# Two attention layers on eight cores: value projection moved between the first two scores, another order between the layers, four mask tiles by the first queue

## The diff under test

The weights of layer 0's value projection get an input and a transfer of their own; its output weights and the value bias move to the third packed input. The value projection of the first four tiles is issued between the scores of step 0 and step 1 instead of behind those of step 1. The masks of key tiles 2 and 3 come as int32 by SyncE's queue, ahead of the value weights, instead of as bf16 by GpSimd's. VectorE's conversion of the bias masks of tiles 0 and 1 moves from step 12 to behind step 15. In the last step ScalarE takes the logarithm behind the second exponential. Between the layers `V1.0` moves ahead of the half scores, `Q1.1` behind `K1.2`, and the deviations and statistics change their order.

```diff
--- before.py
+++ after.py
@@ -46,22 +46,21 @@
 A_COLS = A_B + 5
-B_X, B_W, B_V = 0, HALF, HALF + 2 * P
-B_COLS = B_V + P
 C_W = 0
-C_ROWS = 5 * P
+C_V = 6 * P
+C_ROWS = 7 * P
 BO0, BO1, BV1, GAMMA, BETA = range(5)
...
 FILLS = (
-    [("K0.first", 6, "act"), ("Q0.0", 7, "dve"), ("K0.rest", 4, "act"), ("V0.0", 6, "act"), ("K0.1", 7, "dve"),
+    [("K0.first", 6, "act"), ("Q0.0", 7, "dve"), ("K0.rest", 4, "act"), ("V0.0", 7, "act"), ("K0.1", 7, "dve"),
      ("V0.1", 6, "act"), ("Q0.1", 6, "dve"), ("BO", 6, "dve")]
     + [("O0.0", 6, "dve"), ("O0.1", 4, "dve"), ("O0.2", 0, "dve"), ("T1.0", 6, "act"), ("O0.3", 3, "dve"), ("K1.0", 1, "act"),
-       ("Q1.0", 2, "act"), ("Q1.1", 6, "act")]
-    + [("T1.1", 5, "act"), ("T1.2", 7, "act"), ("K1.1", 4, "act"), ("T1.3", 7, "act"), ("K1.2", 5, "act"),
-       ("V1.0", 0, "dve"), ("V1.1", 7, "dve")]
+       ("Q1.0", 2, "act"), ("V1.0", 5, "dve")]
+    + [("T1.1", 7, "act"), ("T1.2", 4, "act"), ("T1.3", 6, "act"), ("K1.1", 7, "act"), ("K1.2", 4, "act"), ("Q1.1", 0, "act"),
+       ("V1.1", 7, "dve")]
 )
@@ -142,7 +141,8 @@
     pack_a = dram_in("pack_a", (P, A_COLS))
-    pack_b = dram_in("pack_b", (P, B_COLS))
+    pack_b = dram_in("pack_b", (P, HALF))
+    value_weights = dram_in("value_weights", (P, P))
     pack_c = dram_in("pack_c", (P, C_COLS))
@@ -162,9 +162,10 @@
         a_in = sb("a_in", [P, A_COLS])
-        b_in = sb("b_in", [P, B_COLS])
+        b_in = sb("b_in", [P, HALF])
+        w_v0 = sb("w_v0", [P, P])
         c_in = sb("c_in", [P, C_COLS])
-        adj_int = sb("adj_int", [P, 2, HALF], I32)
+        adj_int = sb("adj_int", [P, 4, HALF], I32)
         clip_mask = sb("clip_mask", [P, T * N], BF16)
@@ -200,11 +201,11 @@
 
-        x_t = [a_in[:, A_X:A_X + HALF], b_in[:, B_X:B_X + HALF]]
+        x_t = [a_in[:, A_X:A_X + HALF], b_in[:, :]]
         b_col = {w: a_in[:, A_B + i:A_B + i + 1] for i, w in enumerate(("Q0", "K0", "Q1", "K1", "K1m"))}
         w_t = {"K0": a_in[:, A_W:A_W + P], "Q0": a_in[:, A_W + P:A_W + 2 * P],
-               "V0": b_in[:, B_W:B_W + P], "O0": b_in[:, B_W + P:B_W + 2 * P]}
-        w_t.update({w: c_in[:, C_W + i * P:C_W + (i + 1) * P] for i, w in enumerate(("Q1", "K1", "K1m", "V1", "O1"))})
+               "V0": w_v0[:, :]}
+        w_t.update({w: c_in[:, C_W + i * P:C_W + (i + 1) * P] for i, w in enumerate(("Q1", "K1", "K1m", "V1", "O1", "O0"))})
 
@@ -253,9 +254,10 @@
         a_loaded, b_loaded, c_loaded, x_loaded = (sem(f"{n}_loaded") for n in "abcx")
-        first_adj_loaded = sem("first_adj_loaded")
+        v_loaded = sem("v_loaded")
+        first_adj_loaded = [sem("first_adj_loaded0"), sem("first_adj_loaded1")]
         adj_t_loaded = {b: sem(f"adj_t_loaded{b}") for b in range(1, len(BLOCKS))}
-        first_block_loaded = [sem(f"first_block_loaded{i}") for i in range(3)]
+        first_block_loaded = [sem(f"first_block_loaded{i}") for i in range(2)]
         adj_loaded = sem("adj_loaded")
@@ -285,7 +287,7 @@
 
-        NORM_ORDER = [0, 1, 2, 4, 5, 3, 6, 7] + [2 * PARTS + g for g in range(len(GROUPS))]
+        NORM_ORDER = [0, 1, 2, 4, 6, 3, 5, 7] + [2 * PARTS + g for g in range(len(GROUPS))]
 
@@ -302,10 +304,12 @@
             sp.dma_start(a_in[:, :], pack_a).then_inc(a_loaded, DMA)
-            sp.dma_start(adj_int[:, :, :], adj_t_view[:, 0:2, 0:HALF]).then_inc(first_adj_loaded, DMA)
+            for i in range(2):
+                sp.dma_start(adj_int[:, 2 * i:2 * i + 2, :], adj_t_view[:, 2 * i:2 * i + 2, 0:HALF]).then_inc(first_adj_loaded[i], DMA)
+            sp.dma_start(w_v0[:, :], value_weights).then_inc(v_loaded, DMA)
             sp.dma_start(b_in[:, :], pack_b).then_inc(b_loaded, DMA)
             sp.wait_ge(b_loaded, DMA)
-            sp.wait_ge(first_block_loaded[1], DMA)
+            sp.wait_ge(first_block_loaded[0], DMA)
             sp.dma_start(c_in[:, :], pack_c).then_inc(c_loaded, DMA)
@@ -356,12 +360,13 @@
                 bank_free("BO")
-                pe.matmul(bank_of("BO")[:, 0:P], b_in[:, B_V:B_V + P], w_t["O0"], start=True, stop=True).then_inc(filled, 1)
+                pe.wait_ge(c_loaded, DMA)
+                pe.matmul(bank_of("BO")[:, 0:P], c_in[:, C_V:C_V + P], w_t["O0"], start=True, stop=True).then_inc(filled, 1)
 
...
                 bank_free(name)
-                if name == "V1.0":
+                if name == "Q1.1":
                     pe.wait_ge(half_masked, 1)
@@ -443,7 +448,6 @@
                     pe.wait_ge(consts_made, 4)
-                    taken_from("V0.0")
                 elif sum_bank(s) == 6:
@@ -490,6 +494,7 @@
                 taken_from("K1.2")
+                taken_from("V1.0")
                 pe.wait_ge(q1_moved[0], 2 * DMA)
@@ -501,7 +506,6 @@
                     pe.wait_ge(q1_moved[1], 2 * DMA)
-                    taken_from("V1.0")
                 else:
@@ -593,13 +597,14 @@
             score0(0)
+            pe.wait_ge(v_loaded, DMA)
+            fill("V0.0")
+            project_values0(0)
             for s in range(STEPS):
...
                     pe.wait_ge(b_loaded, DMA)
-                    fill("V0.0")
-                    project_values0(0)
                     fill("K0.1")
@@ -632,32 +637,31 @@
             project_last_out0(3)
-            pe.wait_ge(c_loaded, DMA)
             taken_from("T1.0")
...
             project1("Q1.0")
+            pe.wait_ge(l0_scaled, STEPS - 1)
+            fill("V1.0")
+            project1("V1.0")
             half_scores()
-            fill("Q1.1")
-            project1("Q1.1")
-            pe.wait_ge(l0_scaled, STEPS - 1)
+            pe.wait_ge(l0_logged, STEPS)
             fill("T1.1")
             turn_x1(1)
-            pe.wait_ge(l0_logged, STEPS)
+            pe.wait_ge(l0_scaled, STEPS)
             fill("T1.2")
             turn_x1(2)
+            fill("T1.3")
+            turn_x1(3)
             taken_from("T1.2")
-            pe.wait_ge(l0_scaled, STEPS)
             fill("K1.1")
             project1("K1.1")
-            fill("T1.3")
-            turn_x1(3)
             taken_from("T1.3")
...
             project1("K1.2")
-            fill("V1.0")
-            project1("V1.0")
+            fill("Q1.1")
+            project1("Q1.1")
             other_half_scores()
@@ -713,13 +717,13 @@
 
-            def make_first_clip_masks():
-                dve.wait_ge(first_adj_loaded, DMA)
-                dve.tensor_scalar(clip_mask[:, 0:N].rearrange("p (t q) -> p t q", t=2), adj_int[:, :, :], 0.0, 0.5,
+            def make_first_clip_masks(i):
+                dve.wait_ge(first_adj_loaded[i], DMA)
+                dve.tensor_scalar(clip_mask[:, i * N:(i + 1) * N].rearrange("p (t q) -> p t q", t=2), adj_int[:, 2 * i:2 * i + 2, :], 0.0, 0.5,
                                   ALU.is_equal, ALU.subtract).then_inc(clip_made, 1)
...
             def make_clip_masks(part, at, cols):
-                dve.wait_ge(adj_t_loaded[part] if part else first_block_loaded[at // (2 * HALF) - 1], DMA)
+                dve.wait_ge(adj_t_loaded[part] if part else first_block_loaded[at // (2 * HALF) - 2], DMA)
                 dve.tensor_scalar(clip_mask[:, at:at + cols], clip_mask[:, at:at + cols], 0.0, 0.5, ALU.is_equal, ALU.subtract)\
@@ -886,7 +890,7 @@
             take_queries0(0)
-            make_first_clip_masks()
+            make_first_clip_masks(0)
             for s in range(STEPS + 2):
@@ -897,7 +901,9 @@
                     clip(2 * s + 1)
-                    if s % 2 == 0 and s < 6:
+                    if s == 0:
+                        make_first_clip_masks(1)
+                    elif s % 2 == 0 and s < 6:
                         make_clip_masks(0, (s + 2) * HALF, 2 * HALF)
@@ -907,27 +913,27 @@
                     first_stats(0)
-                if s == 12:
-                    make_bias_masks(0, 2)
                 if s == 13:
...
                     first_stats(1)
+                if s == 16:
+                    make_bias_masks(0, 2)
             last_stats(2)
...
             affine(2)
-            second_stats(2)
-            second_stats(1)
             last_stats(3)
             off_mean(3)
-            normalise0(2)
+            second_stats(1)
+            second_stats(2)
             affine(3)
             second_stats(3)
+            normalise0(2)
             normalise0(3)
+            take_values1("V1.0")
             for h in range(HEADS):
                 half_mask_max(h)
-            take_values1("V1.0")
             for h in range(HEADS):
@@ -1057,13 +1063,15 @@
                 exp0(2 * s)
+                if s == 0:
+                    take_values0(0)
                 if s in (12, 14):
                     deviation(s // 2 - 6)
-                if s:
+                if 0 < s < STEPS - 1:
                     log_sums(s - 1)
                 exp0(2 * s + 1)
-                if s == 0:
-                    take_values0(0)
+                if s == STEPS - 1:
+                    log_sums(s - 1)
                 if s:
@@ -1073,18 +1081,18 @@
             take_turned_x1(0)
```

(21 more changed lines are left out.)

## The computation

```python
def layer0(x):
    scores = clip(q @ k.T / sqrt(32), -10, 10)          # per head
    scores = where(adj == 0, -10, scores)
    out = softmax(scores) @ v @ Wo.T + bo + x
    return (out - mean) * rsqrt(var + eps) * gamma + beta
x = layernorm(x + layer0(x))

def layer1(x):
    scores = where(adj == 0, -inf, q @ k.T / sqrt(32))  # per head
    return nan_to_num(softmax(scores)) @ v @ wo.T + bo
x = layernorm(x + layer1(x))
```

## The kernel as it stood

| | |
|---|---|
| median time, 3 runs | 158.64 us (158.47 to 158.69) |
| profiled execution, its own time | 160.25 us |
| span of the profiled (slowest) core 6 | 158.4 us, granted TensorE clock 0.976 on average |
| spans of the other cores | 154.5 to 156.6 us, clock 0.984 to 1.000 |
| busy, share of the span | PE 89%, DVE 82%, ACT 74%, GpSimd 44% |
| chain that ended last, by engine | PE 64%, DVE 12%, ACT 9%, POOL 4%, DMA 4% |
| first int32 mask transfer, 512 KB | lands 7.1 us after its issue |
| granted clock, 8 to 16 us and 76 to 80 us | 0.79 and 0.59 (1.00 in nearly all other stretches) |
| DVE busy, 48 to 64 us | 15.93 of 16 us |

### Its profile

One profiled execution on the slowest core, in us unless ns is written; L12 is line 12 of the kernel. 1 busy time (PEld: TensorE's weight loads), 2 busy tenths in 40 slices (PEclk: granted clock), 3 DMA queues, 4 the chain that ended last, 5 costly groups with the idle time before them and its releaser, 6 DMA issues.

```text
span 158.4 us, 4196 instructions; the slowest of 8 cores (154.5 to 158.4 us)
## 1 busy us (share of the span) xinstructions
PE 141.5 (89%) x1664; PEld 82.4 (52%) x1664; DVE 129.2 (82%) x246; ACT 116.5 (74%) x206; POOL 69.6 (44%) x62
## 2 busy tenths in 40 slices
PE   7849989999999877896866999999999999999990
PEld 2315223223345545564333867567876777777970
DVE  0287698999999999958537999789989798979952
ACT  3235899979896877966253988898869986998741
POOL 7700004566372997496899999400003100211120
PEclk9986999999999999999599999999999999999999
DMA  5999992299930000000020000030000100001011
GB/s 136 238 145 141 225 199 29 25 143 134 177 58 4 0 4 0 4 2 0 21 50 0 2 0 4 0 70 0 2 4 0 37 0 0 4 3 36 0 37 33
DMA packets 8323, 7.80 MB, mean 49 GB/s; under 512 B 2416, under 2 KB 6512, under 8 KB 8304
## 3 DMA queue, kind: packets, MB, share of 16 engines
q0 software_dynamic: 4976, 3.93, 19.4%
q1 hardware_dynamic: 3328, 3.61, 8.6%
HBM read 10.42 MB, written 0.52 MB: 69 GB/s over the span
## 4 chain that ended last, share of the span: by engine, by line
PE 64%; DVE 12%; ACT 9%; POOL 4%; DMA 4%; issue 4%; SPq 0%; DVEq 0%; POOLq 0%; ACTq 0%
PE psum L532 17%; PE psum L552 9%; PE psum L514 9%; PE psum L437 7%; PE psum L453 6%; PE psum L472 5%; DVE stage L738 5%; DMA adj_int<-adj_t 4%; ACT stage L1027 3%; PE psum L353 2%; PE psum L374 2%; POOL context_sum L1143 2%; DVE scaled L747 2%; ACT ring L989 2%; PE psum L581 1%
## 5 line engine op out<-in xcount | busy, mean ns | idle before, releaser
L738 DVE SCALAR_TENSOR_TENSOR stage<-psum,clip_mask 128x1024 f32<-128x1024 f32 x32 | 37.8, 1215 | 3.1 <-issue 1.6
L989 ACT ACTIVATE ring<-stage 128x1024 f32<-128x1024 f32 x32 | 33.7, 1052 | 7.9 <-DVE stage L738 7.9
L1027 ACT ACTIVATE stage<-stage,row_max 128x1024 f32<-128x1024 f32 x32 | 36.5, 1147 | 2.5 <-DVE row_max L819 2.4
L829 DVE CUSTOM_DVE_ANT_0 stage<-psum,bias_mask 128x1024 f32<-128x1024 f32 x28 | 33.2, 1220 | 5.2 <-issue 4.2
L532 PEld LDWEIGHTS psum<-ident,stage 128*128 128x128 f32 x256 | 27.4, 140 | 14.0 <-ACT stage L1027 7.6
L532 PE MATMUL psum<-ident,stage 128*128 128x128 f32 x256 | 32.8, 278 | 1.6 <-ACT stage L1027 1.2
L1143 POOL TENSOR_TENSOR context_sum<-context_sum,scaled 128x512 f32<-128x512 f32 x11 | 14.1, 1284 | 31.9 <-DVE scaled L747 31.9
L1037 ACT ACTIVATE ring<-psum 128x512 f32<-128x512 f32 x32 | 17.3, 594 | 8.9 <-PE psum L532 8.9
L1177 POOL TENSOR_SCALAR bias_mask<-bias_mask 128x2048 bf16<-128x2048 bf16 x3 | 21.3, 7088 | 0.9 <-issue 0.7
L437 PE MATMUL psum<-q,k 32*128 32x128 f32 (+2 forms) x256 | 18.7, 405 | 3.3 <-DVE stage L738 2.9
L841 DVE COPY ring<-psum 128x512 f32<-128x512 f32 x32 | 20.7, 683 | 0.0
(11 more groups left out here) (111 smaller groups left out, 167.8 us busy)
## 6 DMA issues: line engine op xcount, KB each, us to landing
bias_mask<-adj POOLq DMA_DIRECT2D x1, 2048.0 KB, 18.1
clip_mask<-adj_t POOLq DMA_DIRECT2D x5, 256.0 KB, 12.7
c_in<-pack_c SPq DMA_DIRECT2D x1, 640.0 KB, 9.2
adj_int<-adj_t SPq DMA_DIRECT2D x1, 512.0 KB, 7.1
clip_mask<-adj_t POOLq DMA_DIRECT2D x1, 512.0 KB, 15.3
x_tok<-x SPq DMA_DIRECT2D x1, 512.0 KB, 12.3
b_in<-pack_b SPq DMA_DIRECT2D x1, 448.0 KB, 7.7
a_in<-pack_a SPq DMA_DIRECT2D x1, 386.5 KB, 3.2
```

What stands on the lines that cost most here:

```text
L738: dve.scalar_tensor_tensor(out=stage[:, u % STAGE, :].rearrange("p (h n) -> p h n", h=2), in0=pair_banks(u), scalar=0.5, in1=mask_of(s)[:, ...
L829: dve.tensor_tensor_reduce(out=stage[:, u % STAGE, :], in0=psum[:, 2 * (u % 2):2 * (u % 2) + 2, :].rearrange("p b n -> p (b n)"), in1=bias ...
L989: act.activation(ring[:, u % (2 * RING), :], stage[:, u % STAGE, :], ACT.Exp, scale=EXP_SCALE0).then_inc(l0_exped, 1)
L1027: act.activation(stage[:, u % STAGE, :], stage[:, u % STAGE, :], ACT.Exp, bias=row_max[:, u:u + 1], scale=-1.0, accum_out=row_sum[:, u:u + ...
```

## A guess before measuring

Bound: TensorE's order beside VectorE's clips, then small copies and projections between layers, then full TensorE. 158.64 - 0.2 - 0.9 - 0.3 - 2.7 = 154.5 us, stated as 155.2 for losses in layer 1; range 153.8 to 157.4, 8 in 10.

## Measured

The edit cost 1.7% of the run time.

The changed kernel takes 161.17 us (160.93 to 162.08), the kernel before 158.66 us: ratio 1.017, 95% interval 1.013 to 1.021. The change makes the kernel 1.7% slower, outside the range of the forecast.

What follows compares the result with a forecast made beforehand.

Steps and rivals of the forecast that it cites:

- the start: Ahead of the second scores in layer 0: the value projection moved first fills little of TensorE's idle time, gain 0.2 us.
- the weights' landing: At the start, behind 1 MB of masks: the value projection's weights were estimated to land near 10 us.
- The clock: At the start: the low clock that follows TensorE's 2.56 us idle time stays; within the 0.2 us gain.
- Layer 0: In layer 0: the bias-mask conversion moved into VectorE's idle time, 0.9 us, and the last exponential freed, 0.3 us.
- VectorE's mask conversion: In layer 0: the bias-mask conversion leaves a stretch where VectorE is full for its idle time at the end, 0.9 us.
- the logarithm: At the end of layer 0: the last exponential no longer stands behind a logarithm, gain 0.3 us.
- Between the layers: Between layer 0 and layer 1: earlier half scores and other half's scores, less the wait for late queries, net 2.7 us.
- The half scores: Between the layers: start 0.7 us sooner, probably at full clock, about 1.1 us instead of 2.09, together 1.7 us.
- The other half's scores: Between the layers: come about 4 us sooner, as the query projection (1.51 us) moves behind the keys.
- the wait for the DMA that moves the late queries: Behind the other half's scores: next scores and all transposes wait for the move, 2.1 us from issue, giving back over 1 us.
- The rival in the forecast: Start: weights at 13 us or later, second scores 3 us late, between-layers gain used up, 159.4 us; chance of slower 0.10.

## Looking back

### Why the prediction was wrong

**Main cause.** The masks of key tiles 2 and 3 went as 512 KB of int32 into SyncE's queue, ahead of the value weights and the second half of the tokens, which TensorE needs next in its order. On the slowest core the weights landed at 12.5 us, TensorE stood idle for 4.46 us, and the products behind ran at about half the clock: the third scores (those of step 2) started at 17.4 us instead of 14.2 (medians of the cores), 19.6 instead of 15.9 on the latest. With these masks back on GpSimd's queue and all else of the change kept, the kernel took 155.98 us, 1.7% less than the kernel before; with the masks' transfer alone put into the kernel before it took 3.9% more by the ratio 1.039 (the medians are 165.37 and 159.69 us), of which a part, 2.4 of 5.8 us on the slowest core, arose between the layers and not at the start. With the same transfer put last in the same queue the changed kernel took 1.5% less than before (157.3 against 159.69 us). So what cost was chiefly the place in the queue, not the form or the bytes as such. The order on TensorE was not it: with the value projection put back behind the second scores, and the masks left in front, the third scores still started at 17.3 us and the kernel took 159.91 us.

**The step that failed: the start, forecast as a gain of 0.2 us.** It was a loss, at the third scores, of 3.2 us on the median core and 3.7 on the latest. The forecast put the weights' landing near 10 us; it was 11.3 to 12.5 on the eight cores. From the first mask transfer (512 KB, 7.1 us) one could have read that another 512 KB ahead would cost several microseconds. The forecast also looked at the weights alone: the tokens of the second half stand behind the same masks, and the keys' product needs them. With the weights moved ahead of the masks the projection was hidden and the kernel still took 162.66 us, for then the keys started, behind the tokens, at 14.0 to 16.3 us, and on four cores the first masks came later too. The Trainium skill, page "DMA: Bandwidth & Descriptors", section "Queues, rings and completion order", says that each DMA engine takes the descriptors of one ring in their order. The traces agree: 64 KB of weights landed 9.2 to 10.3 us from issue behind 1 MB of masks, 5.7 to 6.9 behind 512 KB, and 3.0 to 4.0 ahead of both.

**The clock was priced too low.** The forecast took over the clock fall that one core showed before. In the kernel before six of eight cores ran the start at full clock, with TensorE idle for 1.39 us ahead of the second scores. In the changed kernel it was idle for 2.23 to 4.46 us ahead of the value projection, and one or more of the products behind ran slow on six of eight: the keys' product of tiles 4 to 7 took 1.02 us on six cores before, and 1.39 to 2.08 us on five cores after. The time is that of the slowest core, so a dip that becomes common is in nearly every execution's time. The Trainium skill, page "TensorE: Matmul & The Clock Gate", section "Part 1: The HAM clock gate", says that the engine's clock is halved when it has been idle and that activity gives it back; here, on the slowest core, the granted clock was 0.50 (the lower level, 1.2 GHz) from 12 to 16 us, behind 4.46 us without a product, and 1.00 again from 20 us on.

**Layer 0, forecast as a gain of 1.2 us, came within 0.1 us.** From the third scores to the copy of the turned tokens the slowest core took 56.13 us before and 55.03 after; 55.03 was measured again with the masks back on GpSimd's queue. The kernel with only the order between the layers changed took 56.12. No run parts the 0.9 us forecast for VectorE's mask conversion from the 0.3 us for the logarithm.

**Between the layers, forecast as a gain of 2.7 us, was half right.** That order alone gave 1.35 us (157.37 against 158.72 us). The half scores ran at full clock, in 1.14 us instead of 2.09 on the slowest core, as forecast. The other half's scores, measured from the copy of the turned (transposed) tokens, came at 7.95 us in the changed kernel, 3.7 sooner than on the slowest core of before (11.63), near the 4 us forecast from it, but only 2.1 sooner than on the cores at full clock (10.04). What was priced too low comes behind them: the wait for the DMA that moves the late queries was forecast to give back over 1 us. TensorE stood 2.4 us in it, and on the slowest core the first 16 transposes behind it took 3.35 us where 2.23 was the time before, at full clock. The low clock moved. From that copy to the first full-width mask two of eight cores of the kernel before, those with slow half scores, took 16.8 and 16.9 us and the others 15.2; with the new order alone six of eight, with slow products behind the queries' move, took 15.4 to 15.5 us and two took 14.0. So the slowest core gained 1.4 us and the median core nothing. The masks on SyncE's queue add a little here too, wherever they stand in it: the other half's scores came 7.9 to 8.0 us behind the copy, and 7.6 with the masks on GpSimd's queue; why wasn't traced.

**The rival in the forecast was near.** It had the value weights at 13 us or later, the second scores 3 us late and the gain between the layers used up, and gave 159.4 us. The second scores were 3.1 us late (median), from weights that landed at 11.3 to 12.5 us. The gain between the layers was not used up on the slowest core (1.4 us), and yet the time came out 1.8 us above the rival's: it prices 3 us of delay and names no low clock, and on the slowest core the three products behind the wait took 2.08 to 2.09 us each instead of 1.02 to 1.16. The slower side was given too small a chance, 0.10, since the landing was estimated and not bounded. Without the masks' move the kernel took 155.98 us, close to the 155.2 forecast, though partly by errors that cancel: the start gained 1.6 us on the latest core (third scores at 14.3 instead of 15.9), and the stretch between the layers less than forecast.

### What to carry to other kernels

When a transfer moves to another queue, list what stands behind it there and which product waits for each piece; bytes that are needed late belong behind bytes that are needed early, whatever queue was less loaded. Before a product is moved up in an engine's order to fill idle time, bound the landing of its inputs from the landings that the trace shows: everything behind it in the order now waits too. A wait on TensorE costs its length and often the low clock of the products behind it, here on six of eight cores; price it for the slowest core.

### What the hardware showed that was not expected

With the 64 KB of value weights put ahead of the masks in SyncE's queue, the masks came later by more than that size suggests: the first mask conversion started at 8.2 to 11.0 us instead of the 6.7 to 7.9 of the changed kernel, on three cores at 10.5 or later. On four cores the second scores then started at 11.8 to 13.0 us. Why wasn't tested.

The same program spread widely from core to core. In the changed kernel the two cores that waited 2.23 and 2.72 us for the weights ran the value projection, the scores and the keys in 1.12 to 1.16 us each and started the third scores at 15.8 and 15.9 us. The two that waited 4.28 and 4.46 us ran them in 2.07 to 2.09 us each and started the third scores at 19.2 and 19.6 us: 1.6 to 2.2 us more of waiting became 3.3 to 3.8 us. The length of the wait alone doesn't tell it: in the kernel before, a core that waited only 1.79 us ahead of the second scores ran the value projection behind them in 1.76 us, where 1.16 is the time at full clock.
